# Second layer: where the score product, the ReLUs and the gates' transpose stand, and TensorE's tile loop written out

### What does this kernel compute?

```python
# state-space block (CHUNK and heads as in the kernel: chunks of positions, 8 heads of 64)
xBC = silu(conv1d(xBC, taps=4));  dt = softplus(dt + dt_bias)
Y = C.B^T * exp(segsum(A * dt)) @ (x * dt)  +  C @ carried_states * exp(cumsum(A * dt))
y = (Y + x * D) * silu(z);  y = rmsnorm(y) * norm_w;  s = y @ W_out.T
# experts
logits = xt @ Wr + br
gates = entmax_bisect(logits)              # 25 bisections
h = relu(einsum('td,edf->etf', xt, W1) + b1)        # 8 experts, 256 -> 1024
y = einsum('etf,efd->etd', h, W2) + b2
g = silu(einsum('etd,te->td', y, gates))
x = x + s * g
```

### Which lines change?

On VectorE, the multiply of a chunk's decays with its scores and the `x_dec` product move from ahead of an expert's four sums to between the second and the third. On ScalarE, expert 2's first two ReLUs stand between the SiLUs of the convolution, and the decays' exponential (with its table load) stands behind the first two token-major copies. On TensorE, the gates are transposed ahead of expert 1's last product group, the wait for the b2 load stands at its first use, and the loop over tiles is written out in Python.

```diff
@@ tensor
             pe.wait_ge(ahead.w_loaded, 16)
-            pe.wait_ge(b2_loaded, 16)
...
-                def expert_in(e):
+                def expert_in(e, features=range(HF)):
                     pe.wait_ge(w1_loaded[e % 2], 16 * (b * (E // 2) + e // 2 + 1))
-                    for f in range(HF):
+                    for f in features:
...
                 expert_in(0)
-                expert_in(1)
+                expert_in(1, range(HF - 1))
                 pe.wait_ge(gates_ready, b + 1)
                 tiles_t("gt", lambda j: gates[:, j, :], E, 0)
+                expert_in(1, [HF - 1])
                 jobs.wait_emptied(pe, b, "gt")
+                if b == 0:
+                    pe.wait_ge(b2_loaded, 16)
...
-            with pe.Fori(0, B - 1) as b:
-                sequence(b, False)
-            sequence(B - 1, True)
+            for b in range(B):
+                sequence(b, b == B - 1)
@@ scalar
-                def relus(e):
-                    for f in range(HF):
+                def relus(e, features=range(HF)):
+                    for f in features:
...
                 for f in range(FT):
                     nc.scalar.activation(conv[:, f, :], conv[:, f, :], ACT.Silu).then_inc(conv_act, 1)
+                    if f % 2:
+                        relus(2, [f // 2])
                 nc.scalar.activation(c_t[:, :], conv[C_ROW:C_ROW + SN, FT, :], ACT.Silu).then_inc(conv_act, 1)
                 nc.scalar.activation(conv[0:SN, FT, :], conv[0:SN, FT, :], ACT.Silu).then_inc(conv_act, 1)
                 for e in range(1, E):
                     if e + 1 < E:
-                        relus(e + 1)
+                        relus(e + 1, range(FT // 2 if e == 1 else 0, HF))
                     if e == 1:
-                        act.wait_ge(cums_ready, b + 1)
-                        nc.scalar.activation(decays[:, :, :], cums[:, :, :], ACT.Exp).then_inc(decays_ready, 1)
                         for j in range(TJ):
+                            if j == 2:
+                                act.wait_ge(cums_ready, b + 1)
+                                nc.scalar.activation(decays[:, :, :], cums[:, :, :], ACT.Exp).then_inc(decays_ready, 1)
                             copy_out(f"xk{j}", x_tok[:, j, :], SI)
@@ vector
+                def chunk_mix(j):
+                    jobs.wait_emptied(dve, b, f"cb{j}")
+                    dve.wait_ge(mix_exp, b * TJ + j + 1)
+                    V.tensor_tensor(mix[:, j % 2, :, :], mix[:, j % 2, :, :],
+                                    cb[:, j % 2, :].unsqueeze(1).to_broadcast([P, SH, P]), ALU.mult).then_inc(mix_ready, 1)
+                    V.tensor_tensor(heads(x_dec[:, j % 2, :]), heads(x_dt[:, j, :]), per_head(decays[:, 2, j * SH:(j + 1) * SH]),
+                                    ALU.mult).then_inc(mix_ready, 1)
...
-                    if 1 <= e < 1 + TJ:
-                        j = e - 1
-                        jobs.wait_emptied(dve, b, f"cb{j}")
-                        dve.wait_ge(mix_exp, b * TJ + j + 1)
-                        V.tensor_tensor(mix[:, j % 2, :, :], mix[:, j % 2, :, :],
-                                        cb[:, j % 2, :].unsqueeze(1).to_broadcast([P, SH, P]), ALU.mult).then_inc(mix_ready, 1)
-                        V.tensor_tensor(heads(x_dec[:, j % 2, :]), heads(x_dt[:, j, :]), per_head(decays[:, 2, j * SH:(j + 1) * SH]),
-                                        ALU.mult).then_inc(mix_ready, 1)
...
                     if e < 6 or is_last:
                         for j in range(TJ):
                             expert_sum(e, j)
+                            if j == 1 and e < 1 + TJ:
+                                chunk_mix(e - 1)
```

### What does the profiler show before the change?

How to read it: one execution, slowest core, us unless ns; L and a number is a source line. 1 busy time by engine, 2 the same in 40 slices (tenths; PEclk the granted TensorE clock), 3 DMA queues, 4 the chain that set the end, 5 groups by cost and what they waited for, 6 DMA issues and landing times. The chain is left out here.

```text
span 4759.9 us, 56732 instructions
## 1 busy us (share of the span) xinstructions
PE 4433.4 (93%) x19733; PEld 2584.9 (54%) x19733; DVE 2499.0 (53%) x5806; ACT 1688.8 (35%) x3238; POOL 200.0 (4%) x324
## 2 busy tenths in 40 slices
PE   7999989999999999999999997999797896899997
PEld 3444446656666665666667565666465443333332
DVE  6666642342524334252433425886877776566664
ACT  3444432232222223232222323444342221355554
POOL 1222200000000000000000000000000000000000
PEclk9999989999999999999999998999898998899999
DMA  2001012111121211112112111000000000101011
GB/s 82 16 17 35 13 45 84 68 58 76 63 80 54 80 72 58 75 57 86 54 71 80 58 67 41 0 1 1 0 1 17 0 1 17 20 14 20 15 19 40
DMA packets 50485, 196.76 MB, mean 41 GB/s; under 512 B 9592, under 2 KB 19200, under 8 KB 32904
## 3 DMA queue, kind: packets, MB, share of 16 engines
q1 hardware_dynamic: 49392, 192.84, 12.2%
q10 hardware_dynamic: 816, 0.20, 0.0%
HBM read 169.54 MB, written 4.33 MB: 37 GB/s over the span
## 5 line engine op out<-in xcount | busy, mean ns | idle before, releaser
L1078 PE MATMUL l_exp_out<-l_w,l_hidden 128*128 128x256 f32 x4096 | 919.2, 385 | 24.4 <-DVE l_moe L1332 24.0
L1068 PE MATMUL l_hid<-l_xn_t,l_w 128*128 128x512 f32 x2048 | 895.3, 595 | 15.3 <-ACT l_hidden L1190 15.3
L1078 PEld LDWEIGHTS l_exp_out<-l_w,l_hidden 128*128 128x128 f32 x4096 | 781.7, 192 | 149.2 <-DVE l_moe L1332 30.4
L1190 ACT ACTIVATE l_hidden<-l_hid,l_w 128x512 f32<-128x512 f32 x512 | 350.7, 686 | 980.0 <-PE l_hid L1068 980.0
L1068 PEld LDWEIGHTS l_hid<-l_xn_t,l_w 128*128 128x128 f32 x2048 | 390.2, 191 | 490.7 <-issue 466.3
L446 DVE TENSOR_REDUCE l3f_row_max<-l3f_bank 128x1 f32<-128x512 f32 x512 | 328.0, 686 | 187.5 <-PE l3f_bank L329 187.2
L402 ACT ACTIVATE l3f_prob_t<-l3f_bank 128x512 f32<-128x512 f32 x512 | 278.1, 595 | 226.3 <-PE l3f_bank L336 226.1
L1332 DVE SCALAR_TENSOR_TENSOR l_moe<-l_exp_out,l_gates,l_moe 128x256 f32<-128x256 f32 x256 | 122.8, 482 | 447.1 <-PE l_exp_out L1078 442.4
L336 PE MATMUL l3f_bank<-l3f_qk_t 32*128 32x512 f32 x1024 | 312.5, 637 | 2.9 <-ACT l3f_prob_t L402 2.5
L443 DVE CUSTOM_DVE_ANT_0 l_masked<-l_bank,l_mask 128x256 f32<-128x256 f32 (+3 forms) x512 | 226.7, 487 | 157.2 <-PE l_bank L329 156.3
L329 PE MATMUL l3f_bank<-l3f_qk_t 32*128 32x512 f32 x1024 | 298.7, 646 | 8.3 <-DMA l3f_qk_t<-l3f_set_rows 8.0
(11 more groups left out here) (444 smaller groups left out, 6103.9 us busy)
## 6 DMA issues: line engine op xcount, KB each, us to landing
l_w<-in_w SPq DMA_DIRECT2D x128, 1024.0 KB, 4.9
l_mix<-l_cum SPq DMA_DIRECT2D x32, 512.0 KB, 3.9
l_qk_t<-l_packed SPq DMA_DIRECT2D x128, 64.0 KB
l3f_qk_t<-l3f_packed SPq DMA_DIRECT2D x128, 64.0 KB
all_x<-in_x SPq DMA_DIRECT2D x8, 512.0 KB, 6.1
out_x<-all_x SPq DMA_DIRECT2D x8, 512.0 KB, 5.7
l_hidden<-in_fp4w SPq DMA_DIRECT2D x1, 2304.0 KB
l_qk_t<-l_max_rows SPq DMA_DIRECT2D x128, 2.0 KB
```

What stands on the lines that cost most here:

```text
L1068: ins = nc.tensor.matmul(bank[:, :], w1[:, e % 2, c, f * P:(f + 1) * P], xn_t[:, c, :], start=c == 0, stop=c == CT - 1)
L1078: ins = nc.tensor.matmul(bank[:, 0:C], hidden[:, e % 2, f, j * P:(j + 1) * P], w2[:, e % 2, f, :], start=f == 0, stop=f == HF - 1)
L1190: hid.empty(nc.scalar.activation(hidden[:, e % 2, f, :], bank[:, :], ACT.Relu, bias=w[:, B1][:, e * HF + f:e * HF + f + 1]), (e, f))
```

### How long did it take before?

| What | Value |
|---|---|
| Median of three runs | 4760.85 us (4756.86 to 4766.2) |
| Profiled execution: own time, span | 4761.68 us, 4759.9 us |
| TensorE (PE) busy | 4433.4 us, 93% of the span |
| VectorE (DVE) busy | 2499.0 us, 53% |
| ScalarE (ACT) busy | 1688.8 us, 35% |
| Granted TensorE clock, mean of the span | 0.967 |
| Expert 2's eight `expert_in` groups, undisturbed (1881.09) | 13.90 us, 1.74 us a group |
| Six SiLUs, up to expert 2's first ReLU (1841.91 to 1845.32) | 3.41 us |
| Scores' multiply and `x_dec` of chunk 0, up to the next sum (1868.72 to 1871.86) | 3.14 us |
| Copy of the transposed gates (1822.27) | 0.68 us |
| Table load ahead of the decays' exponential (1859.04) | 1.28 us |

### What was expected?

The prediction took TensorE to bound the second layer. From 4760.9 us it took 58 us for removed waits and 30 us for the clock, giving 4673 us, range 4650 to 4712.

### Faster or slower?

The kernel now needs 1.6% less time.

The changed kernel took 4683.95 us (median of four runs, 4679.96 to 4684.6) against 4760.11 us before (four runs, 4756.86 to 4766.2): ratio 0.9839, 95% interval 0.9823 to 0.9854, a gain of 76.2 us (1.6%). The profiled execution took 4679.96 us (span 4678.2 us, before 4759.9 us), so the two traces differ by 81.7 us.

A forecast was written before the change was run, and what follows sets the result against it.

The forecast's parts named there:

- Each wait loses its cause: TensorE, second layer's eight tiles: the change removes what causes each listed idle wait, 64.0 us in all.
- The slack at the ReLUs: Expert 2's first ReLU, behind two SiLUs instead of six, frees its bank about 0.7 us before TensorE wants it.
- The b2 load: TensorE's one-time wait for the b2 load in the second layer, counted as 6.3 us of removable idle time.
- 58 of the 64 us: TensorE idle time in the second layer: 58 us counted as gained, as slack is small at the ReLUs and copies.
- 5.0 us a tile, 40 us over eight; I count 30: TensorE's granted clock, 0.91 and 0.92 on two stretches of a tile, could be 1.00; 30 us counted as gained.
- The doubt at that step: The clock drop at the gates may stay, because the b2 products that follow use only eight rows.
- The other side: Written-out TensorE code's instruction fetches collide with weight loads, stalling some 12 us a tile: about 4770 us; slower 0.02.
- 88 us: The whole forecast gain in the second layer: 58 us of TensorE's idle time and 30 us of clock.
- its 0.95 for faster: Chance given to the changed kernel being faster, beside same 0.03 and slower 0.02.

### Why was the prediction right in direction and in its main mechanism, and its time 11 us too short?

**The main cause.** The gain of 76.2 us (4760.11 to 4683.95 us) is above all idle time of TensorE inside the second layer's tiles. Between the two traces, which differ by 81.7 us, the layer's tiles lost 55.0 us of idle time and 22.5 us of busy time for the same matmuls, about 15 of them the clock's. The largest part hangs on the multiply: with it alone put back ahead of the expert sums the kernel took 4739.32 us, 55 more. From the second to the seventh tile the changed kernel needs 268.8 us a tile, with no idle time and a granted clock of 1.00.

**"Each wait loses its cause": held, for the five waits that came in six to eight tiles.** The waits for the expert sums (24.0 us), the ReLUs (15.3), the transposed gates (6.2), the token-major copies (5.6) and the loop's turn (6.6), 57.7 us together, all went to nothing. Moved alone into the kernel before, the multiply took its 24 us wait away and left the others as they were. Putting one thing back into the changed kernel brought its wait back: 33.4 us with the multiply ahead of the sums, 15.3 with the SiLUs ahead of the ReLUs, 6.2 with the gates behind the last group, 4.5 with the loop. For the sums the cause was larger than the 3.2 us that the forecast gave for the multiply and the x_dec product: in the kernel before, VectorE first stood idle for 3.55 us until ScalarE's exponentials came, and held the sums back for that too:

```profile
1868.72 1.72 DVE L1408 TENSOR_TENSOR l_mix<-l_mix,l_cb 128x1024 f32<-128x1024 f32 x1 [3.55 <-ACT l_mix L1228]
```

Behind two sums, the multiply followed them at once (1018.20 and 1018.80 in the changed kernel's trace).

**The slack at the ReLUs: less than said, and enough.** The forecast had the first ReLU free its bank 0.7 us early; the second tile shows about 0.4 us. TensorE waited for it in no tile, and at the copies neither, so the 6 us that the forecast took off for small slack (58 of 64 us) were not lost there.

**The b2 load, counted among the 64 us with its 6.3 us: mis-sized.** The wait was listed under the load, but behind it stood the start of the layer, for which the changed kernel's trace names VectorE's queue, which marks the banks as empty, as the releaser (VectorE's last addition of the first layer ends at 639.6 us, TensorE starts at 641.4). With the b2 wait away TensorE waited 5.1 us at the same place, so 1.2 us were to be had.

**The first tile: left out of the sum.** VectorE's bisections, not TensorE, set when the first gates come. TensorE arrives sooner and waits 9.1 us instead of 6.3, which adds 2.8 us of idle time. The group that was moved behind the transposes also runs after that wait, at a low clock: with the transposes before it and the b2 products behind it, TensorE ran at 0.50 from 700.86 to 708.92 us. What that cost is not shown. With the gates' transpose alone put back, the first tile was 2.0 us less busy than in the changed kernel, but with the ReLUs alone put back, and this group where the change has it, it was 4.4 us less busy.

**"58 of the 64 us": close by luck.** The idle time that went was 56.1 us: 57.7 at the five waits and 1.2 at the b2 load, less 2.8 at the first gates. The forecast took off 6 us for slack that cost nothing, and had nothing off for the b2 load's other 5.1 us and the first tile's 2.8. These errors cancel to 2 us.

**The clock, "5.0 us a tile, 40 us over eight; I count 30": the step that missed most.** Time at the lower clock fell from 47.8 to 17.1 us in the layer, worth about 15.4 us (an estimate: half of the difference, as the lower level is half of the full clock), which is half of the 30. The 5.0 us were read from one tile and multiplied by eight. That tile had 10.2 us at the lower clock, worth the 5 us that it was busier than its neighbours, while of the other tiles from the second to the seventh two had 3.4 and three had none; it took 282.2 us where its neighbours took 276.9, all of them with about 7 us of waits. The doubt at that step was put on the b2 products with their eight rows; the runs do not bear it out: in the changed kernel no fall follows those products in any tile behind the first, nor with the gates' transpose put back, where the 0.77 us gap stands ahead of them.

**Busy time at full clock: put at nothing.** The layer's busy time fell by 22.5 us, some 7 more than the clock's 15.4. Tiles of the kernel before whose clock never fell were busy 269.7 us, those of the changed kernel 268.8. Gaps that were put back brought some of it back without a fall: 0.3 us in the one tile without a fall where only the ReLUs were put back (269.04 us), and 2.6 us over the layer where only the loop was. Why matmuls near a gap count longer stays open.

**Costs by single gap do not add up.** Taking the multiply's wait out of the kernel before returned 23.8 us of idle time and just 2.1 us of busy time, although the clock had fallen behind that wait in four of the eight tiles: the falls then came behind the gates' gap instead, in each tile from the second to the seventh where it had been two of them. Putting the same wait back into the changed kernel cost 20.6 us of busy time beside 33.7 us of idle time, 55 us by the medians. So the multiply's place is worth about 29 us as the first fix (4765.28 to 4736.41 us, 19 to 39 by the interval of the ratio) and 55 us as the last. Part of that is the wait itself: with the decays' exponential behind two of the copies TensorE is not held up at the copies and comes to the third sum's bank 0.9 us sooner after the cumulative sums' product, and VectorE's multiply runs 0.4 us longer (2.15 against 1.72 us), so that a multiply ahead of the sums makes TensorE wait 4.1 us a tile instead of 2.7. With the exponential put back as well the wait was 22.2 us in all, and the kernel took 4719 us instead of 4739. In the changed kernel the multiply stands where this lateness meets no wait.

**The other side did not come.** With the loop put back TensorE idled 0.6 to 1.0 us at each of six turns, and the kernel took 4688 us, 4 us more than written out; the trace of the written-out kernel shows no stall of issue inside the layer's tiles.

**The account.** The forecast had 88 us. The two traces differ by 81.7: 56.1 us of idle time (58 forecast), about 15.4 of clock and 7.1 of busy time at full clock in the layer's tiles (30 forecast for the clock), 1.0 of busy time ahead of the first tile, and 2.0 in later layers. The medians differ by 76.2 us. The 5 us between these two figures are not explained by any step; layers that no edit touches took 9 us less in one execution than in another, so differences of a few microseconds between single traces carry no cause. The gain is clear of noise, but at 1.6% it is under 2%, as the forecast's own 4673 us was (1.8%); if "same" means within 2%, its 0.95 for faster did not fit its own number.

### What carries over to other kernels?

A wait of the bounding engine that comes once a tile was worth its length times the tiles here: all 57.7 us of them went. A wait that comes once may have another right behind it, so before counting that of a first instruction, look at what else starts there, and at what the engine will reach sooner (5.1 and 2.8 us here). What the clock adds has to be summed over all tiles, since one tile can show far more than the mean (5.0 us against 1.9 here, or 2.8 with the busy time at full clock); and it belongs to the set of gaps, so what the removal of one gives back depends on those that stay. When an operation only has to be early for a later stage, put it behind the ones that free a bank.

### What did the runs show of the hardware?

Whether the granted clock fell did not follow from the gap alone. The same 1.9 us gap was followed by 10 us at 0.83 in one tile and at 1.00 in another of the same execution, with only the ReLUs put back. A mean of 0.83 over 10 us is 3.4 us at the lower of the two levels (1.2 GHz), or 1.7 us lost; 0.73 behind the 4.1 us wait, with only the multiply put back, is 5.4 us at it, or 2.7 us lost. These are estimates. The Trainium skill's page TensorE: Matmul & The Clock Gate (Part 1, What's actually happening) says that the gate has two levels only, and that how many matmuls run at the low one varies from run to run with the phase; the trace agrees on the variation, 0.83 and 1.00 behind equal gaps.

VectorE's two products take longer beside GpSimd's work: in the second tile of the changed kernel the `x_dec` product took 1.57 us in chunk 0, while GpSimd multiplied the copies by D, and 0.68 us in chunk 1, where it did not, and the scores' multiply 1.72 us against 1.22. With only the multiply put back ahead of the sums it took 2.15 us in chunk 0 and 1.23 us in chunk 2. The Trainium skill's page SBUF — State Buffer (SBUF: two separate sides) says that the two engines share a pair of ports that one instruction holds while the other waits; the longer times fit, though no run took GpSimd's work away.
